# One eviction of 2048 score columns per attention unit, in place of two of 1024

## The diff under test

The two evictions of a unit become one of 2048 columns over both halves of `pS`. The products of a unit wait once, at their head, for the previous unit's eviction; all four are issued at the head of a slot. The eviction waits for all four. `low` holds one minimum per head, and the bias adds its constant to it without taking the smaller of two.

```diff
-        low, nbias = t.sb("low", [P, HEADS, 2]), t.sb("nbias", [P, HEADS])
+        low, nbias = t.sb("low", [P, HEADS]), t.sb("nbias", [P, HEADS])
...
-                if u >= 1:
-                    pe.wait_ge(scaled, 2 * u + half - 1)
+                if u and half == 0:
+                    pe.wait_ge(scaled, u)
                 for w in range(2):
...
-                    if s < UNITS:
-                        scores(s, half)
+                    if s < UNITS and half == 0:
+                        scores(s, 0)
+                        scores(s, 1)
...
-            def evict(u, half):
+            def evict(u):
...
-                dve.wait_ge(scored, 2 * u + half + 1)
-                if half == 0 and u >= RING:
+                dve.wait_ge(scored, 2 * u + 2)
+                if u >= RING:
                     dve.wait_ge(exped, u - RING + 1)
-                nc.vector.tensor_scalar(SS[:, u % RING, half * HALF:(half + 1) * HALF], pS[:, half, :], g.NQS[:, q, h:h + 1],
-                                        None, ALU.mult, ALU.min, accum_out=low[:, h, half:half + 1]).then_inc(scaled, 1)
+                nc.vector.tensor_scalar(SS[:, u % RING, :], pS[:].rearrange("p a n -> p (a n)"), g.NQS[:, q, h:h + 1],
+                                        None, ALU.mult, ALU.min, accum_out=low[:, h:h + 1]).then_inc(scaled, 1)
...
-                    if s < UNITS:
-                        evict(s, half)
                     if half == 0:
+                        if s < UNITS:
+                            evict(s)
                         if 0 <= s - TURN_LAG < UNITS:
...
-                pool.wait_ge(scaled, 2 * u + 2)
-                nc.gpsimd.tensor_scalar(nbias[:, h:h + 1], low[:, h, 0:1], low[:, h, 1:2], LN255, ALU.min,
-                                        ALU.add).then_inc(biased, 1)
+                pool.wait_ge(scaled, u + 1)
+                nc.gpsimd.tensor_scalar(nbias[:, h:h + 1], low[:, h:h + 1], LN255, None, ALU.add).then_inc(biased, 1)
```

## The computation

```python
q = _fq_sym(q * scale, axis=-1); k = _fq_sym(k, axis=-1); v = _fq_sym(v, axis=2)
attn = jnp.einsum('bhqd,bhkd->bhqk', q, k)
attn = jax.nn.softmax(attn.astype(jnp.float32), axis=-1)
attn = _fq_unsigned(attn, axis=-1)          # 8 bits, scaled by the row's maximum
out = jnp.einsum('bhqk,bhkd->bhqd', attn, v)
return out @ Wp + bp
```

## Baseline

| what | value |
|---|---|
| time, median of three runs | 1582.47 us |
| time of the profiled execution | 1588.54 us |
| span of the profiled execution | 1586.4 us |
| PE (TensorE matmul) busy | 1199.7 us (76%) |
| DVE (VectorE) busy | 1256.3 us (79%) |
| ACT (ScalarE) busy | 969.9 us (61%) |
| POOL (GpSimd) busy | 829.7 us (52%) |
| evictions of scores, DVE L1511, x512 | 634.5 us, 1268 ns each |
| score products, PE L1382, x1024 | 367.2 us |
| first score product of unit 0 to last eviction | about 590 to 1465 us |

### Its profile

One profiled execution on the slowest core, in us unless ns is written; L12 is line 12 of the kernel. 1 busy time (PEld: TensorE's weight loads), 2 busy tenths in 40 slices (PEclk: granted clock), 3 DMA queues, 4 the chain that ended last, 5 costly groups with the idle time before them and its releaser, 6 DMA issues.

```text
span 1586.4 us, 24369 instructions
## 1 busy us (share of the span) xinstructions
PE 1199.7 (76%) x8240; PEld 573.4 (36%) x8240; DVE 1256.3 (79%) x2125; ACT 969.9 (61%) x1067; POOL 829.7 (52%) x791
## 2 busy tenths in 40 slices
PE   2767774789967636877877787888888788788796
PEld 1334332345433311333333443344334344333342
DVE  4978897578765428999999999989999989998121
ACT  4647673777726626666766667666777766767120
POOL 4535552000050006777777778766777866877420
PEclk9988897799978865577766999998999999999899
DMA  7545453410078643655555555566555666655432
GB/s 293 191 145 147 133 146 100 154 39 1 1 285 261 232 149 125 188 171 178 168 169 171 181 173 183 171 202 218 187 180 186 196 205 194 194 188 163 132 94 87
DMA packets 281626, 260.96 MB, mean 165 GB/s; under 512 B 58785, under 2 KB 225697, under 8 KB 278690
## 3 DMA queue, kind: packets, MB, share of 16 engines
q1 hardware_dynamic: 269538, 255.13, 50.6%
q10 hardware_dynamic: 11968, 4.33, 1.0%
HBM read 162.80 MB, written 96.60 MB: 164 GB/s over the span
## 4 chain that ended last, share of the span: by engine, by line
POOL 36%; issue 16%; PE 6%; DVE 3%; ACT 1%; DMA 0%; POOLq 0%; SPq 0%; DVEq 0%; ACTq 0%
POOL at_ET L1607 27%; POOL at_nbias L1598 4%; PE at_pG L1471 3%; PE at_pG L1454 2%; POOL at_HT L1648 2%; DVE at_SS L1511 2%; POOL at_ON L1616 1%; DVE at_EW L1520 1%; DVE X L1557 0%; POOL at_rstd L1636 0%; POOL at_OT L1656 0%; ACT at_E L1698 0%; POOL at_wp L1592 0%; POOL X L1625 0%; DMA at_wp<-in_Wp 0%
## 5 line engine op out<-in xcount | busy, mean ns | idle before, releaser
L1698 ACT ACTIVATE at_E<-at_SS,at_nbias 128x2048 uint8<-128x2048 f32 x256 | 512.6, 2002 | 264.7 <-POOL at_nbias L1598 264.1
L1511 DVE TENSOR_SCALAR_CACHE_REDUCE at_SS<-at_pS,NQS 128x1024 f32<-128x1024 f32 x512 | 634.5, 1268 | 49.5 <-PE at_pS L1382 48.4
L1607 POOL CAST at_ET<-at_EP 128x2048 f16<-128x2048 uint8 x256 | 484.0, 1891 | 13.5 <-DMA at_EP<-e_scratch 0.3
L1382 PE MATMUL at_pS<-KT,at_QT 128*128 128x512 bf16 x1024 | 367.2, 446 | 115.4 <-DVE at_SS L1511 92.7
L1395 PEld LDWEIGHTS at_pO<-VI,at_ET 128*128 128x128 f16 x4096 | 169.7, 100 | 268.2 <-POOL at_ET L1607 158.5
L1395 PE MATMUL at_pO<-VI,at_ET 128*128 128x32 f16 x4096 | 184.4, 181 | 75.6 <-POOL at_ET L1607 54.8
L1454 PE MATMUL at_pG<-X 128*128 128x512 f16 x704 | 200.7, 386 | 1.9 <-DVE X L1548 1.9
L1520 DVE STREAM_TRANSPOSE at_EW<-at_E 128x512 uint32<-128x512 uint32 x256 | 181.2, 708 | 8.5 <-ACT at_E L1698 8.5
L1598 POOL TENSOR_SCALAR at_nbias<-at_low 128x1 f32<-128x1 f32 x256 | 74.1, 289 | 207.9 <-DVE at_SS L1511 198.1
L1382 PEld LDWEIGHTS at_pS<-KT,at_QT 128*128 128x128 bf16 x1024 | 71.6, 101 | 203.0 <-DVE at_SS L1511 133.1
L1471 PE MATMUL at_pG<-X,at_HT 128*128 128x512 f16 x352 | 96.3, 407 | 12.8 <-DVE X L1557 8.4
(11 more groups left out here) (218 smaller groups left out, 1677.5 us busy)
## 6 DMA issues: line engine op xcount, KB each, us to landing
e_scratch<-at_EW SPq DMA_DIRECT2D x256, 256.0 KB, 2.1
at_EP<-e_scratch SPq DMA_DIRECT2D x256, 256.0 KB, 3.0
mx_raw<-in_w SPq DMA_DIRECT2D x16, 1024.0 KB, 6.5
X<-up_scratch SPq DMA_DIRECT2D x44, 256.0 KB, 3.2
X<-down_scratch SPq DMA_DIRECT2D x88, 128.0 KB, 2.8
f_raw<-in_w SPq DMA_DIRECT2D x12, 704.0 KB, 4.4
qr_raw<-in_w SPq DMA_DIRECT2D x12, 704.0 KB, 11.1
kt_scratch<-mx_KTS SPq DMA_DIRECT2D x16, 512.0 KB, 4.3
```

The source lines that it names most:

```text
L1382: ins = nc.tensor.matmul(pS[:, half, 512 * w:512 * w + 512], QT[:, i, :], g.KT[:, head_of(u), lo:lo + 512], start=True, stop=True)
L1511: nc.vector.tensor_scalar(SS[:, u % RING, half * HALF:(half + 1) * HALF], pS[:, half, :], g.NQS[:, q, h:h + 1], None, ALU.mult, ALU.min, a ...
L1607: nc.gpsimd.tensor_copy(ET[:, r].rearrange("p g k (a j) -> p g k a j", a=4), EP[:, r].bitcast(U8).rearrange("p (a g j k) -> p g k a j", a= ...
L1698: nc.scalar.activation(E[:, u % 2, :], SS[:, u % RING, :], ACT.Exp, bias=nbias[:, h:h + 1], scale=-1.0, accum_out=total[:, q % 2, h:h + 1] ...
```

## A guess before measuring

VectorE was taken to bound the attention, with eviction and refill becoming a serial loop after the change. 1582 us plus 110 (about 85 in the first 88 units, 25 in the other 168) gave 1690 us, range 1625 to 1755.

## Measured

The kernel now needs 8.1% more time.

The changed kernel takes 1712.78 us (median of 4 runs, 1711.56 to 1715.12), the kernel before 1583.03 us beside it: a ratio of 1.081, 95% interval 1.079 to 1.083, or 129.8 us slower. The profiled execution has a span of 1711.4 us.

A forecast was written before the change was run, and what follows sets the result against it.

The forecast's parts named there:

- The saving: VectorE per unit: one eviction's start and one minimum read removed; two 1.27 us evictions become one of 2.4, gaining 0.1 to 0.3 us.
- The loop: Eviction and refill of pS in series, plus 0.1 us for two signals: 3.5 us at full clock, 4.4 us at half.
- The first 88 units: Units before feed-forward work joins, about two thirds of the time at half clock: 4.1 us for 3.15, about 85 us more.
- The other 168 units: Units at granted clock 0.98, some slots with TensorE projection work too: 3.6 us for 3.45, about 25 us more.
- The sum: Whole kernel: 1582 us plus 110 us from both parts of the unit loop, predicted as 1690 us.
- The way to the other side: Attention loop: eviction 2.25 us, refill always at full clock, loop 3.2 us, giving 1545 us; chance of faster 0.04.
- Two rivals: Posed with the experiments: wide eviction delays bias and exponential; feed-forward products and weighted sums queue behind four score products. No chances given.

## Afterwards

### Why the prediction was right, and where a term was too small

The main cause: one eviction over both halves of the score tile makes it a single buffer, so that the next unit's products start only when the whole eviction is done, and the next eviction only when all four products are. A kernel with this wait taken away, and the width, the order and the amount of work kept, took 1567 us (it uses the two halves in turn and leaves out half of the scores, so it only serves to measure); with the wait it is 1713 us, and 1583 us before the change. VectorE's wait for products grew from 48 to 202 us.

- The saving was forecast as 0.1 to 0.3 us per unit on VectorE, with an eviction of 2.4 us. That saving held, near its lower end: from an eviction's start to the read of its minimum are 2.28 us, where two narrow ones one behind the other take 2.41 us. The Trainium skill, "VectorE: DVE Perf Modes", section on the TRN2 errata, gives 120 cycles plus one per column at 0.96 GHz for a float32 source in PSUM: an estimate of 2.26 us for 2048 columns and 1.19 us for 1024. The traces agree, with 2.28 and 1.20 us.
- The loop was forecast as eviction plus refill plus two signals, 3.5 us at full clock and 4.4 us at half. The timeline shows 3.49 and 4.34 us; four products take 1.04 and 1.89 us, as estimated from pairs. Two small errors cancelled in the sum: the eviction was taken 0.12 us too long, and the two signals, put at 0.1 us without a row, take 0.17 us at full clock.
- The first 88 units were forecast at 4.1 us for 3.15, 85 us more; they took 4.26 for 3.26, 87 us more. Both levels were put 0.1 to 0.2 us low, so the difference held. The granted clock of this part did fall further, from 0.66 to 0.59, as was said to be possible. With extra products that kept TensorE busy there, the granted clock rose to 0.98 and the kernel took 1659 us.
- The other 168 units are the term that was too small. They were forecast at 3.6 us for 3.45, 25 us more, and took 3.73 for 3.50, 39 us more. The loop itself was right at 3.49 us; slots that are longer than it were allowed only 0.1 us on average, and take 0.24, or 40 us in all. In the trace 25 of these 40 us lie in 25 slots where TensorE comes late to the score products, and in 22 of these products of the output projection run right up to them; 7 us lie in 14 slots that VectorE's other work fills, and 5 us in 7 slots with the products near half clock. So the projection was seen as a cause of longer slots, and its price was put too low. The clock of the first part has no share in this: with it near full, these units took 3.73 us as well.
- The sum was 110 us and the measured rise 130 us, to 1713 us, inside the range of 1625 to 1755 us.
- The way to the other side, a faster kernel, asked for an eviction of 2.25 us and a refill at full clock, with a loop of 3.2 us. By the forecast's own terms that loop is 2.25 + 1.05 + 0.1 = 3.4 us, so this way was drawn too short. Even with the clock near full in the first part a unit took 3.5 us from 600 to 700 us, since the transposition of 0.71 us does not fill the 1.2 us of refill and signals, and the gap comes in every unit.

Two rivals fell. All four products at the head of a slot, with the two narrow evictions and their own waits kept, took 1588 us beside 1585 us, although TensorE then waited 207 us for evictions in place of 93 us; VectorE's wait for products, 56 us, is what stayed small. And the wide eviction is no cost: putting two narrow ones into the serial loop took 1750 us, 37 us more than the wide one.

The Trainium skill, "Perfetto Trace Analysis", section on optimizing Tensor performance, says that independent groups of products should rotate through different PSUM banks, so that the eviction of one overlaps the products of the next. The runs agree: 145 us lie between the kernel with that rotation and the one without. Its section on Scalar and DVE operations says that larger operations can raise throughput where the engine is saturated. The runs agree, as far as a kernel that leaves out half of the scores can show it: with the overlap kept, the kernel with the wide eviction takes 18 us less than the kernel before. Here the overlap counts for more than the larger operation.

### What to carry to other kernels

Before two instructions on the two halves of a buffer are merged, look at who refills the halves. If the merged instruction frees both at once, its double buffer becomes a single one, and the price per round is the refill less what other work fits beside it: here 1.2 us of refill and signals with 0.7 us of transposition beside it at full clock, set against 0.13 us saved. A producer that is put into such a loop also waits longer, and where its clock falls for it, the refill itself grows; read the granted clock by stretch before the refill is priced.

### What the runs showed of the hardware

More work on TensorE made the kernel 53 us faster: 352 products that nobody uses raised the granted clock of 600 to 700 us from 0.50 to 1.00, and the four products of the refill there went from 1.89 to about 1.04 us. In the changed kernel TensorE has waits of 2.0 to 2.5 us ahead of every group of score products in that stretch; with the extra products, near 645 us, they are 1.2 to 1.3 us. Half clock cost next to nothing where VectorE had its products in time: with the order of the products alone changed, the granted clock of 600 to 700 us was 0.60 and the kernel took 1588 us, beside 1585 us. The Trainium skill, "TensorE: Matmul & The Clock Gate", section on depth-cycling of the PSUM queue, tells of a kernel whose short pauses between groups of products made the clock go back and forth between its two levels, with a median of 379 ns for a product of 512 columns at full clock. The trace agrees: the score products of the changed kernel have a median of 379 and a maximum of 634 ns, and the granted clock of 700 to 900 us lies at 0.60 to 0.62, a mean of stretches at either level.
